# First stage of an audio tower: ten weight places, six token places, weights split at every second step

## What was changed

The ring of split weights has ten places (one for each contraction block) in place of eleven, that of split tokens six in place of five. The ten weights of the next product are begun at other steps: five in the last pair of the product before, from its step 3, and five in the product's own first pair, at steps 0, 2, 4, 6 and 7. Gates and values are done at other steps of the last product, the four values of chunk 2 at steps 26 to 29 in place of all at 29. The work itself, instruction by instruction, is the same.

```diff
--- before.py
+++ after.py
@@ -312,7 +312,7 @@
     STEPS = NI * PAIR * KH
     MB = 4
     W = 512
-    NS, NT, NR, NWR = KH + 1, 5, 6, 6
+    NS, NT, NR, NWR = KH, 6, 6, 6
     TAIL = 2
     with ExitStack() as ctx:
         mem = Memory(nc, ctx, "up")
@@ -393,7 +393,7 @@
         w_sums = [q for q in range(NI * KH) if len(SEVEN[q // KH].a) == 2]
         nth_w_sum = {q: n for n, q in enumerate(w_sums)}
 
-        FILL = [(1, 9), (2, 4), (2, 6), (2, 7), (2, 8), (2, 9), (3, 1), (3, 2), (3, 3), (3, 4)]
+        FILL = [(2, 3), (2, 4), (2, 6), (2, 7), (2, 8), (3, 0), (3, 2), (3, 4), (3, 6), (3, 7)]
         begins = {kk - 1: kk for kk in range(1, KH)}
         for p in range(1, NI):
             for kk, (pr, at) in enumerate(FILL):
@@ -416,11 +416,11 @@
         assert RT * len(TOKC) == TOKP and RT == 4 * P
         G6, G7 = KH * group(5, 0), KH * group(6, 0)
         GATE_AT = {0: (G6 + 12, G6 + 13, G6 + 14, G6 + 15), 2: (G6 + 16, G6 + 17, G6 + 18, G6 + 19),
-                   1: (G6 + 20, G6 + 22, G6 + 23, G6 + 24), 4: (G6 + 25, G6 + 27, G7 + 2, G7 + 8),
-                   3: (G7 + 9, G7 + 9, G7 + 10, G7 + 10), 5: (G7 + 11, G7 + 11, G7 + 12, G7 + 12)}
-        VALUE_AT = {1: (G7 + 13, G7 + 13, G7 + 14, G7 + 14), 3: (G7 + 15, G7 + 16, G7 + 17, G7 + 18),
-                    0: (G7 + 19, G7 + 19, G7 + 20, G7 + 20), 5: (G7 + 21, G7 + 21, G7 + 22, G7 + 22),
-                    2: (G7 + 29, G7 + 29, G7 + 29, G7 + 29)}
+                   1: (G6 + 20, G6 + 22, G6 + 23, G6 + 24), 4: (G6 + 25, G6 + 27, G7 + 1, G7 + 3),
+                   3: (G7 + 10, G7 + 10, G7 + 11, G7 + 11), 5: (G7 + 12, G7 + 12, G7 + 13, G7 + 13)}
+        VALUE_AT = {1: (G7 + 14, G7 + 14, G7 + 15, G7 + 16), 3: (G7 + 17, G7 + 18, G7 + 19, G7 + 19),
+                    0: (G7 + 20, G7 + 20, G7 + 21, G7 + 21), 5: (G7 + 22, G7 + 22, G7 + 23, G7 + 23),
+                    2: (G7 + 26, G7 + 27, G7 + 28, G7 + 29)}
         gates = sorted((x, c, m) for c in GATE_AT for m, x in enumerate(GATE_AT[c]))
         values = sorted((x, c, m) for c in VALUE_AT for m, x in enumerate(VALUE_AT[c]))
         nth_gate = {(c, m): n for n, (x, c, m) in enumerate(gates)}
```

## The program it belongs to

```python
x = x.reshape(B, T_pad // 8, C * 8)                     # 32 x 94 tokens of 2560 numbers
x = x * rsqrt(mean(x * x) + 1e-6) * ln_pre_w
h = einsum('btd,hd->bth', x, w1)                        # w1 is 1024 x 2560
h = silu(h[..., 512:]) * h[..., :512]
y = einsum('btd,od->bto', h, w2)
...                                                     # norm, latent attention, output product,
...                                                     # router and low-rank experts
```

## Baseline

| what | value |
|---|---|
| median of 3 runs | 2426.39 us (2421.67 to 2427.18) |
| the profiled execution | 2427.59 us, its span 2425.9 us |
| TensorE matmul busy | 2325.9 us, 96% |
| VectorE, ScalarE, GpSimd busy | 1821.9, 1242.8, 1205.4 us (75%, 51%, 50%) |
| token sum on GpSimd (L551) | x150, mean 1471 ns, idle before 148.8 us |
| low part of tokens on VectorE (L682) | x210, mean 1070 ns, idle before 102.1 us, nearly all for ScalarE |
| high part of tokens on ScalarE (L609) | x210, mean 622 ns, idle before 253.9 us, mostly for GpSimd |
| first matmul of the stage | at 10.0 us |
| last matmul of the stage | at 589.2 us |

### Profiler output for the unedited kernel

One profiled execution on the slowest core, in us unless ns is written; L12 is line 12 of the kernel. 1 busy time (PEld: TensorE's weight loads), 2 busy tenths in 40 slices (PEclk: granted clock), 3 DMA queues, 4 the chain that ended last, 5 costly groups with the idle time before them and its releaser, 6 DMA issues. The chain is left out here.

```text
span 2425.9 us, 45879 instructions
## 1 busy us (share of the span) xinstructions
PE 2325.9 (96%) x14640; PEld 2038.6 (84%) x14640; DVE 1821.9 (75%) x3575; ACT 1242.8 (51%) x3742; POOL 1205.4 (50%) x1012
## 2 busy tenths in 40 slices
PE   8999999998999979999999999899999998999998
PEld 6888888876667758999999999888888877999998
DVE  8996767886567748989898989655776566777775
ACT  5566654452455548999999999723322223111110
POOL 5566776662123336677767776510675553111110
PEclk9999999999999979999999999899999999999999
DMA  7764567778467730111111112296888987122221
GB/s 247 240 220 149 180 211 258 256 228 308 148 215 230 231 133 17 61 49 47 51 56 52 44 51 69 76 337 189 248 250 232 299 267 264 53 70 70 70 69 52
DMA packets 319400, 382.00 MB, mean 157 GB/s; under 512 B 23680, under 2 KB 227968, under 8 KB 319104
## 3 DMA queue, kind: packets, MB, share of 16 engines
q1 hardware_dynamic: 311472, 352.30, 46.0%
q0 software_dynamic: 7184, 25.69, 2.7%
q10 hardware_dynamic: 576, 2.10, 0.3%
HBM read 297.68 MB, written 81.80 MB: 156 GB/s over the span
## 5 line engine op out<-in xcount | busy, mean ns | idle before, releaser
L1547 ACT ACTIVATE attn_prob<-attn_prob,attn_bias 94x94 f32<-94x94 f32 x1024 | 366.8, 361 | 48.1 <-DVE attn_bias L1623 46.8
L682 DVE TENSOR_TENSOR up_t_lo<-early_raw,up_t_hi 128x512 fp32r<-128x512 f32 (+1 forms) x210 | 224.0, 1070 | 102.1 <-ACT up_t_hi L609 99.7
L551 POOL TENSOR_TENSOR early_raw<-early_raw 128x512 f32<-128x512 f32 (+1 forms) x150 | 220.2, 1471 | 148.8 <-DMA early_raw<-x_f 72.6
L1668 POOL TENSOR_TENSOR attn_prob<-attn_prob,attn_share 94x752 f32<-94x752 f32 x128 | 188.1, 1470 | 179.2 <-DVE attn_share L1631 179.2
L1926 POOL TENSOR_TENSOR early_raw<-early_raw 128x512 f32<-128x512 f32 x120 | 169.5, 1417 | 198.8 <-DMA early_raw<-o_t 198.8
L1976 DVE TENSOR_TENSOR out_t_lo<-early_raw,out_t_hi 128x512 fp32r<-128x512 f32 x168 | 160.7, 960 | 136.1 <-ACT out_t_hi L1940 134.6
L609 ACT ACTIVATE up_t_hi<-early_raw 128x512 fp32r<-128x512 f32 (+1 forms) x210 | 130.6, 622 | 253.9 <-POOL early_raw L551 168.1
L1940 ACT ACTIVATE out_t_hi<-early_raw 128x512 fp32r<-128x512 f32 x168 | 105.0, 631 | 300.6 <-POOL early_raw L1926 157.9
L746 PE MATMUL up_ps<-up_t_lo,early_s_hi 128*128 128x512 f32 (+1 forms) x616 | 240.0, 390 | 11.1 <-DVE up_t_lo L682 11.1
L747 PE MATMUL up_ps<-up_t_hi,early_s_lo 128*128 128x512 f32 (+1 forms) x616 | 238.2, 387 | 0.0
L748 PE MATMUL up_ps<-up_t_hi,early_s_hi 128*128 128x512 f32 (+1 forms) x616 | 238.2, 387 | 0.0
(11 more groups left out here) (267 smaller groups left out, 6623.9 us busy)
## 6 DMA issues: line engine op xcount, KB each, us to landing
early_raw<-o_t SPq DMA_DIRECT2D x288, 256.0 KB, 4.8
early_raw<-x_f SPq DMA_DIRECT2D x240, 256.0 KB, 4.0
shared_ring<-w SPq DMA_DIRECT2D x120, 256.0 KB, 3.9
early_raw<-x_f SPq DMA_DIRECT2D x120, 240.0 KB, 3.7
shared_ring<-wvo SPq DMA_DIRECT2D x96, 256.0 KB, 4.8
o_t<-attn_o_t SPq DMA_DIRECT2D x128, 188.0 KB, 1.9
shared_ring<-wo SPq DMA_DIRECT2D x32, 512.0 KB, 6.7
y<-early_raw POOLq DMA_DIRECT2D x24, 512.0 KB, 3.7
```

Source lines behind the costliest of these rows:

```text
L551: nc.gpsimd.tensor_tensor(both[n % 2][:, 0:w], a, b, SEVEN[i].op_b).then_inc(both_done, 1)
L682: nc.vector.tensor_tensor(t_lo[s % NT][:, 0:w], src, t_hi[s % NT][:, 0:w], ALU.subtract).then_inc(lo_done, 1)
L1547: last = nc.scalar.activation(prob[u % NPR][0:SEQ, h, part], prob[u % NPR][0:SEQ, h, part], ACT.Exp, bias=bias[u % 2][0:SEQ, n:n + 1], sca ...
L1668: nc.gpsimd.tensor_tensor(p4, p4, share[u % 2][0:SEQ, :].unsqueeze(2).broadcast_to((SEQ, 8, SEQ)), ALU.mult).then_inc(prob_done, 1)
```

## A guess before measuring

The prediction took TensorE to bound the first stage, so only its waits could be returned: 4 + 1 + 0.5 = 5.5 us off 2426.4, forecast 2421.0 us, 8 times in 10 within 2415.5 to 2427.5.

## On the chip

Run time stayed within half a per cent, down by 0.37%.

The changed kernel takes 2415.3 us (median, 2410.71 to 2417.84), the kernel before 2423.26 us beside it (2421.67 to 2427.18): a ratio of 0.9963, 95% interval 0.9951 to 0.9976. By the ratio that is 9.0 us less (2423.26 x 0.0037; the interval gives 5.8 to 11.9), by the two medians 8.0, where 5.5 us less had been forecast.

The account below looks back on a forecast made before the run.

Parts of the forecast that it names:

- The likeliest outcome by the forecast: Whole kernel: time within 0.3% of the kernel before, chance 0.62; faster by over 0.3% had 0.28, slower 0.10.
- TensorE bounds the stage: First stage, some 580 us: other engines' work hidden behind matmuls; 14.0 us of waits at its own matmuls, 10.0 the first load.
- The stall near 519 us comes from GpSimd: Last product, about step 185: two GpSimd sums of about 1.5 us each exceed a 2.75 us step; the five-token lead runs out.
- Four of the 5 us around that stall: Stretch 510 to 530 us: 23 missing matmuls x 0.217 us = 5.0 us, waits and clock together; 4 come back.
- Other short waits: First stage, outside the stall near 519 us and the end: short TensorE waits worth 0.5 us.
- The sixth token place: Near 519 us: a sixth token place lengthens the lead, part of the 4 us given back there.
- The value products moved off the last step: End of first stage: three of four products holding DVE 2.49 us before its last takes move up, giving about 1 us.
- Ten weight places cost nothing: A product's first weights: lead falls from five to four steps, 4 x 2.75 = 11 us, enough, so 0 us.
- The strongest way to slower: Product changes: weights 8 and 9 meet takes and gates; three stalls, each 2.5 us and as much in clock: 2434 us; slower 0.10.

## Afterwards

### Why the prediction was wrong

The direction was right, the size was not: 5.5 us off were forecast, and 9.0 came by the ratio of the timed runs (0.9963, 0.9951 to 0.9976), 8.0 by their medians. The time was 2415.3 us against 2421.0 forecast, just outside the range that began at 2415.5. Part of that distance is the starting point: 5.5 us were taken off 2426.4 us, the median of three runs of the kernel before, and six runs put it at 2423.26. The likeliest outcome by the forecast, within 0.3% of the kernel before (0.62), did not come; at 0.37% less, with an interval of 0.24 to 0.49%, the time is past that line, but not clear of it.

**The main cause of the gain** is the rhythm in which the weights are begun, because of the order of SyncE's load queue. A weight's load needs a free raw place, the buffer in which it lands unsplit; there are six, and a weight that is a sum takes two. Weights at nearly every step ask for the place that the pair three back still holds. SyncE stops at them, before the change for 5.0 us at 505 to 510 us, and the token loads behind them come late; with the new rhythm alone the only stop from 490 us on is one of 0.3 us. The new rhythm put alone into the kernel before takes 0.9976 of its time (0.9963 to 0.9988) and cuts the first stage, first matmul to last, from 579.24 to 573.22 us. The crowded rhythm put back alone into the changed kernel brings the stage from 570.83 to 580.27 us and the ratio back to 0.9990; 3.8 of these 9.4 us are a wait at 579 us, long after the last weight load, and are not explained by it. The sharpest test kept the crowded rhythm, with ten places for split weights: eight raw weight places in place of six cut the stage from 585.57 to 575.60 us and the ratio from 1.0016 to 0.9983, with GpSimd's sums in the same steps. That pair of kernels starts its first weight four steps later than the kernel before, for which the same cause is read from its trace.

| from the kernel before to the kernel after, by profiles | stage | gap to the next stage | sum, change |
|---|---|---|---|
| before | 579.24 us | 10.23 us | 589.47 us |
| + new rhythm | 573.22 us | 10.21 us | 583.43, -6.0 us |
| + sixth token place, ten weight places | 569.87 us | 10.08 us | 579.95, -3.5 us |
| + gates and values at new steps | 570.83 us | 8.41 us | 579.24, -0.7 us |

Each row is one profiled execution. The first 57 us of the stage, in which no kernel waits, differ by up to 0.9 us between them. Without them the three steps are -6.4, -2.6 and -1.2 us.

Step by step:

- *TensorE bounds the stage, and only its waits can be given back.* Right. Without waits the stage takes 569.87 us, and the changed kernel takes 570.83. The list of waits was short by one, though: its 14.0 us leave out a wait of 1.02 us at 585 us, which stands at another line of the program.
- *The stall near 519 us comes from GpSimd, which has two sums of 1.5 us in a step of 2.75 us.* Place right, cause wrong. In the trace of before GpSimd sits idle for 3.0 us ahead of the late token sum. Its arithmetic was true but it was not what ended the wait: with ten split and eight raw weight places and the same sums one wait of 0.34 us is left from 500 to 530 us, where with six raw places there were five, of 0.37 to 1.53 us. The queue of SyncE would have told it before the change was made: no token load from 504.95 to 510.82 us, and SyncE standing for 5.0 us of that at a weight load.
- *Four of the 5 us around that stall come back.* Mis-sized by a little: all of it did. From 510 to 530 us the matmuls rose from 69 to 92. They start 0.227 us apart there (0.217 only for the chunks of 480 tokens), so this is 23 x 0.227 = 5.2 us, waits and clock together.
- *Other short waits are worth 0.5 us.* This is the term that failed. They were taken as the trace prints them, and in part left out. The trace of before shows waits of 0.41, 0.43, 0.29 and 1.02 us outside the stall; each costs 0.27 us more than its print (last section), so they are 2.15 + 4 x 0.27 = 3.2 us. All but 0.2 us of print went, and 5.2 + 3.2 = 8.4 us is what the stage lost.
- *The sixth token place lengthens the lead at 519 us.* Right that it helps, wrong where. With the new rhythm and five places there is no wait before 570 us; the sixth place helps over a later pause in the flow of tokens, 4.88 us of idle VectorE at 562 to 567 us, where the stores of the results and the next stage's weights stand in SyncE's queue among the last tokens. Taking it out again brought waits of 1.94 and 0.78 us and a stage of 573.90 us, 3.1 us longer; the timed runs, 0.9973 of before (0.9957 to 0.9988) and 0.9963 (0.9951 to 0.9976), do not tell the two apart. Under the crowded rhythm six places were not enough: a wait of 2.45 us stands there. That those stores and loads make the pause was not tried.
- *The value products moved off the last step give 1 us.* Too small by the profiles: 1.7 us in the gap between the stages, of which 0.45 is taken back by a short wait in the last steps of the stage. In the timed runs the old steps (ratio 0.9959) and the new ones (0.9963) can't be told apart, so no gain of this term is shown by time.
- *Ten weight places cost nothing.* Right in the new rhythm: with ten places and with eleven, five token places in both, every part of the stage between the first 57 us and the last pair of chunks is the same to 0.01 us, and no wait stands there. In the crowded rhythm it would have been wrong: ten places, with the first weight four steps later, take 585.57 us in place of 579.24, and the whole 1.0016 of the time (1.0005 to 1.0028).
- *The strongest way to slower, late weights and gates at the product changes, 2434 us.* It did not come. No wait at a product change is left. By its own prices, three stalls of 5 us on top of 2421.0, the time would have been 2436.

The profiles sum to 10.2 us, the timed runs to 9.0 with an interval of 5.8 to 11.9; the two agree. The profiled execution of before, 2427.59 us, was itself 4.3 us over the median of its kernel, that of after, 2417.19 us, 1.9 us.

### What to carry to other kernels

Where one queue issues two kinds of loads, as SyncE's does here, a load that waits for its buffer also holds back the loads behind it (no token load for 5.9 us). Read the queue's own waits just ahead of a stall, with their times and not only their total, before putting it down to a busy compute engine: here stops of 7 us came and went without harm some 20 us before the product change, while one of 5.0 us, ending some 8 us after the change, was followed by the stall. Space the loads of the scarcer buffer so that its place is free when its turn comes; here that took 6.0 us off a stage of 579 us, and where the loads stayed crowded two more buffers took 10.0 us off one of 586. Price short waits of TensorE by the distance between matmul starts, not by the printed idle time, and add up all lines at which they stand.

### What the runs showed of the hardware

A printed wait of TensorE understates its cost. Around the wait printed as 0.41 us in the kernel before, matmul starts that are otherwise 0.23 us apart lie 0.80 us apart, and the next one another 0.34:

```profile
186.84 0.39 PE L748 MATMUL up_ps<-up_t_hi,early_s_hi 128*128 128x512 f32 x1
187.64 0.50 PE L746 MATMUL up_ps<-up_t_lo,early_s_hi 128*128 128x512 f32 x1 [0.41 <-DVE up_t_lo L682]
187.98 0.40 PE L747 MATMUL up_ps<-up_t_hi,early_s_lo 128*128 128x512 f32 x1
188.21 0.39 PE L748 MATMUL up_ps<-up_t_hi,early_s_hi 128*128 128x512 f32 x1
```

That is 0.57 + 0.11 = 0.68 us for a print of 0.41, or 0.27 more; the wait printed as 0.17 us in the kernel after costs 0.44 in the same way. The Trainium skill, page "Perfetto Trace Analysis", section "Tensor Engine Instruction (MATMUL, LD_WEIGHTS)", says that the end of a matmul is an estimate of the profiler and not an observation; these rows fit with it, since matmuls printed as 0.39 us long start 0.23 us apart, though they do not show by themselves where a matmul ends.

The six waits of before print 5.0 us and cost 579.24 - 569.87 = 9.4 us against the run without any (the changed kernel with gates and values at their old steps). Of the difference of 4.4 us, 6 x 0.27 = 1.6 is this, 0.4 + 1.3 = 1.7 the clock of 0.96 and 0.87 in the 20 us from 510 us, and 0.5 the first 57 us of the stage, where neither run waits; 0.6 us is left open. The clock did not fall each time: with ten weight places, six raw ones and the crowded rhythm the stretches from 500 to 530 us, with waits of 0.80, 0.39, 1.02, 1.53 and 0.37 us, kept 1.00, while in the same run the 10 us from 350 us, with one wait of 1.90 us, show 0.83.

VectorE's low part of a weight (128x512) took 0.69 us at 515.24 us, while GpSimd was idle, and 1.78 us at 508.16 us beside a GpSimd sum of 1.71 us, in the kernel before. The Trainium skill, page "GPSIMD Engine Reference", section "1. Specifications", has the two engines share their SBUF interfaces and contend when VectorE reads two SBUF inputs, as this subtraction does; the rows agree.
